# Convolution taps read from the projection's PSUM bank, and the second group's front moved into the first layer's end, in a one-core fp32 Mamba block kernel

## The chip, the cores and the metric

One core of one Trainium2 chip. The metric is the device time of one execution in microseconds. TensorE (PE) does the matmuls, VectorE (DVE) and ScalarE (ACT) the element-wise work from SBUF and PSUM, GpSimd (POOL) element-wise work from SBUF alone, and SyncE (SP) starts the transfers.

## The reference

Three layers run over 2048 tokens of width 256, each with a residual: a feed-forward layer with retrieved experts, a Mamba-2 style attention layer (with a scan over chunks) and the same feed-forward layer again. What the change touches:

```
# attention layer
zxbcdt = u @ W_in.T                       # 512 gate columns z, 640 columns xBC, 8 step sizes dt
xpad = pad(xBC, 3 rows of zeros in front)
conv = sum_k conv_w[:, k] * xpad[:, k:k + L, :]   # 4 taps: each token and the three before it
xBC = silu(conv)                          # x (512), B (64), C (64)
y = ssd_scan(x * dt, A * dt, B, C) + D * x
out = rmsnorm(y * silu(z)) @ W_out.T
# feed-forward layer
queries = (h @ W_q).reshape(2, n, 64)     # scored against two sets of 64 keys
# the 8 best pairs choose among 512 experts; their weights scale expert products,
# a gated hidden layer of 1024 is added
```

## The kernel before

Everything stays in SBUF; tokens lie in 16 tiles of 128. The feed-forward layer (ffn) runs over 4 blocks of 4 tiles, and in a block over 12 units: 8 of the hidden layer, 4 of experts. Matmuls of fp32 precision are made of three passes over a high and a low part of each operand (split3, L1355); ScalarE writes the high part, GpSimd or VectorE the low part. `products(u)` (L1485) fills PSUM banks 0 to 3, ScalarE and VectorE make a product of them, and two units later `accumulate` (L1465) multiplies it into banks 4 and 5. The units of one block run into the next (START is 6). VectorE's routing of the next block, ten parts, is spread over units 6 to 15 by the table PARTS (L599). Its scores come from `raw_scores` (L1454), a ScalarE copy (L969) and `token_scores` (L1459), which transposes them.

The attention layer runs over 8 groups of 2 tiles. Each engine has its own hand-written order (`group` on each), in which the front of the next group (layer norm transposed, projected to five chunks of 128 channels, convolved, decays) is woven into the scan and output of the current one. `project` (L1547) writes a chunk into one of two banks in turn. `conv_in` on ScalarE (L1088) copies three columns of history and the 256 of the bank into the SBUF tile U, applies the last tap and the bias from the bank, and stores the new history; its counter `u` lets VectorE start, and lets TensorE reuse the bank two chunks later. `conv` on VectorE (L764) adds the other three taps from U at L773, in place. Between taps it runs short steps of two chains (step sizes by a series, and the RMS factor). `conv_silu` on ScalarE (L1101) ends a chunk. When the step sizes are known, GpSimd makes two 128x1024 products with the triangle (`scan_in`, L1298), of which TensorE makes the decay sums. GpSimd's `inputs` (L1302) scales the tokens by step sizes and decays.

The front of the first group is computed early, in the last two blocks of the first ffn, by `front_early` and `front_late` on every engine, with banks 6 and 7. After the first layer's last accumulation VectorE's `finished` (L614) adds the residual, and TensorE waits for it ahead of the first group (L1667).

TensorE's order in a group is output of the first tile, `sums` (L1554), projections 3 and 4, `gate` of the next group, transposes of the second tile (`gated_t`), `decay_sums`, `tokens`, output of the second tile. ScalarE's order at the end of a group is `conv_in` 4, the gate's Silu, `conv_silu` 3, the transposed tile's copy, `conv_silu` 4, then the decays, which need another activation table.

At the end of the kernel GpSimd makes the last low part, TensorE accumulates 4 tiles, VectorE adds the residual of 4 tiles, and SP sends the block's 512 KB in one transfer (L378).

## Time and profile before

| | us |
|---|---|
| three timed runs | 735.53, 738.06, 739.01 |
| the profiled execution | 735.64 |
| its span | 733.7 |
| PE busy | 658.1 |
| DVE busy | 558.6 |
| ACT busy | 326.4 |
| POOL busy | 300.6 |

By stage: loading and the first ffn to 251, the attention layer to about 521, the second ffn to the end. Times are microseconds from the start of the span. A row of the timeline has start, duration, engine, line, operation, output and input tiles, shape, count, and in brackets the engine's idle time ahead of it with what ended it. Rows of matmuls overlap by the length of TensorE's pipeline. A line number can be that of a helper: L1346 and L1352 are all plain matmuls and transposes, which are told apart by tiles and shapes.

### The profile page before, as it was taken

Reading aid. Unit: us, or ns where it says so; the run is one execution under the profiler, and the core shown is the slowest. Engines: PE = TensorE matmul, PEld = TensorE weight load, DVE = VectorE, ACT = ScalarE, POOL = GpSimd, SP = SyncE. Lnnn points to the kernel's source line nnn. Section 1 sums busy time; section 2 is a strip of 40 time slices with the busy share of each in tenths; the row PEclk is TensorE's granted clock in tenths of the full one; section 3 lists DMA queues with packets and bytes.
Section 4 is the critical chain, followed back from the end, with each engine's and each line's share of the span. In section 5 each row is a group of like instructions: output and inputs, shape, how many; then the busy total and the mean of one; then the engine's idle time right before and its main releaser. Section 6 shows DMA issues by size and latency. Waiting matters only on the chain.

```text
span 733.7 us, 11945 instructions
## 1 busy us (share of the span) xinstructions
PE 658.1 (90%) x3728; PEld 535.9 (73%) x3728; DVE 558.6 (76%) x1421; ACT 326.4 (44%) x670; POOL 300.6 (41%) x214
## 2 busy tenths in 40 slices
PE   0678999999999988989898989989798999999996
PEld 0557888988889666757575756566587888889886
DVE  4998886797989567777696858785789895876931
ACT  3454423525336435454555555462353524325232
POOL 5255473545625614242323232322035553733632
PEclk9999999999999989999999999998999999999999
DMA  9101000000000000000000000000000000000000
GB/s 342 59 1 66 0 1 1 0 0 1 0 1 1 1 2 0 1 1 1 0 0 0 0 0 0 0 0 1 0 2 1 1 29 0 3 25 0 29 0 29
DMA packets 6276, 11.05 MB, mean 15 GB/s; under 512 B 737, under 2 KB 5089, under 8 KB 5857
## 3 DMA queue, kind: packets, MB, share of 16 engines
q1 hardware_dynamic: 6240, 10.62, 4.0%
q8 instruction: 18, 0.29, 0.2%
q14 instruction: 18, 0.14, 0.1%
HBM read 8.52 MB, written 2.10 MB: 14 GB/s over the span
## 4 chain that ended last, share of the span: by engine, by line
PE 54%; issue 18%; DVE 18%; POOL 7%; ACT 1%; SPq 1%; DVEq 1%; POOLq 0%; ACTq 0%
PE bank L1346 34%; PE bank L1481 15%; PE bank L1352 3%; POOL adiag L1298 3%; POOL work L1306 2%; DVE rs L419 1%; PE bank L1610 1%; POOL work L1310 1%; DVE equal L558 1%; DVE work L464 1%; DVE work L582 1%; DVE equal L555 1%; DVE work L560 1%; DVE workr L679 1%; DVE stats L459 1%
## 5 line engine op out<-in xcount | busy, mean ns | idle before, releaser
L1219 POOL TENSOR_TENSOR workr<-work,workr 128x512 fp32r<-128x512 f32 x64 | 90.4, 1414 | 171.4 <-ACT workr L950 171.4
L1481 PEld LDWEIGHTS bank<-wd,workr 128*128 128x128 f32 x768 | 99.7, 191 | 7.5 <-issue 2.3
L1481 PE MATMUL bank<-wd,workr 128*128 128x256 f32 x768 | 102.9, 283 | 1.6 <-DVE x L620 1.6
L1346 PE MATMUL bank<-workr,wg 128*128 (+1 forms) x384 | 103.0, 403 | 0.9 <-DVE work L582 0.9
L1346 PE MATMUL bank<-workr,wu 128*128 (+1 forms) x384 | 97.5, 389 | 0.0
L773 DVE SCALAR_TENSOR_TENSOR work<-work,small 128x256 f32<-128x256 f32 x120 | 82.9, 691 | 17.0 <-ACT hist L1099 15.1
L950 ACT ACTIVATE workr<-work 128x512 fp32r<-128x512 f32 x64 | 40.4, 631 | 123.6 <-DVE work L582 106.9
L1352 PE MATMUL bank<-cst,work 128*128 128x128 f32 (+1 forms) x400 | 63.6, 283 | 33.7 <-DVE work L464 24.9
L1352 PEld LDWEIGHTS bank<-cst,work 128*128 128x128 f32 (+1 forms) x400 | 47.4, 145 | 61.2 <-issue 43.3
L1346 PEld LDWEIGHTS bank<-workr,wu 128*128 128x128 f32 x384 | 72.1, 188 | 15.4
L1346 PE MATMUL bank<-workr 128*128 128x256 f32 (+2 forms) x432 | 75.6, 319 | 7.4 <-DVE workr L783 5.4
L1346 PEld LDWEIGHTS bank<-workr,wg 128*128 128x128 f32 x384 | 69.3, 190 | 16.9 <-issue 3.9
L582 DVE SCALAR_TENSOR_TENSOR work<-work,bank 128x512 f32<-128x512 f32 x64 | 43.8, 684 | 46.5 <-PE bank L1346 31.3
L1346 PEld LDWEIGHTS bank<-workr 128*128 128x128 f32 x432 | 61.3, 201 | 13.0 <-DVE workr L783 6.7
L1223 POOL TENSOR_TENSOR workr<-work,workr 128x512 fp32r<-128x512 f32 x32 | 42.9, 1342 | 46.2 <-ACT workr L962 46.2
L1231 POOL TENSOR_TENSOR work<-work 128x512 f32<-128x512 f32 x32 | 51.2, 1619 | 8.4 <-DVE work L537 8.4
L1481 PEld LDWEIGHTS bank<-ue,workr 128*128 128x128 f32 x384 | 50.0, 191 | 3.8 <-POOL workr L1223 0.9
L1346 PE MATMUL bank<-workr,de 128*128 (+1 forms) x192 | 52.3, 407 | 0.0
L1481 PE MATMUL bank<-ue,workr 128*128 128x256 f32 x384 | 51.5, 284 | 0.7 <-POOL workr L1223 0.7
L1306 POOL TENSOR_TENSOR work<-work 128x512 f32<-128x512 f32 x16 | 21.4, 1339 | 72.9 <-ACT work L1126 72.9
L944 ACT ACTIVATE work<-bank 128x512 f32<-128x512 f32 x64 | 37.9, 592 | 19.1 <-PE bank L1346 18.9
L1316 POOL TENSOR_TENSOR state<-state,work 64x512 f32<-64x512 f32 x16 | 17.6, 1103 | 69.2 <-PE bank L1346 69.1
(147 smaller groups left out, 1181.8 us busy)
## 6 DMA issues: line engine op xcount, KB each, us to landing
x<-in_u SPq DMA_DIRECT2D x4, 512.0 KB, 6.6
out<-x SPq DMA_DIRECT2D x4, 512.0 KB, 3.0
work<-in_wu SPq DMA_DIRECT2D x1, 1024.0 KB, 5.6
work<-in_wg SPq DMA_DIRECT2D x1, 1024.0 KB, 7.6
work<-in_wd SPq DMA_DIRECT2D x1, 1024.0 KB, 11.6
work<-in_win SPq DMA_DIRECT2D x1, 640.0 KB, 3.5
work<-in_de SPq DMA_DIRECT2D x1, 512.0 KB, 11.0
work<-in_ue SPq DMA_DIRECT2D x1, 512.0 KB, 11.7
```

The costliest lines, as they stand in the source:

```text
L582: v.scalar_tensor_tensor(gu[:, f % 2, :], TG[:, f % 2, :], 2.0, bank[pair("F", f) + 1][:, :], ALU.mult, ALU.mult)\
L773: w = v.scalar_tensor_tensor(dst, U[:, p % 2, k:k + AT], convw[:, c, k:k + 1], dst, ALU.mult, ALU.add)
L944: s.activation(TG[:, f % 2, :], bank[pair("F", f)][:, :], ACT.Silu).then_inc(S["tg"], 1)
L950: s.activation(gus[:, HI, f % 2, :], gu[:, f % 2, :], ACT.Copy).then_inc(S["guh"], 1)
L1219: gp.tensor_tensor(gus[:, LO, n % 2, :], gu[:, n % 2, :], gus[:, HI, n % 2, :].bitcast(fp32), ALU.subtract)\
L1223: gp.tensor_tensor(coefs[:, LO, n % 2, :], coef[:, n % 2, :], coefs[:, HI, n % 2, :].bitcast(fp32), ALU.subtract)\
L1231: gp.tensor_tensor(W[:, g, :].rearrange("p (x j) -> p x j", j=NKEY), ekey[:, g, 0:NKEY].unsqueeze(1).to_broadcast([P, XKEYS, NKEY]), exn[: ...
L1298: gp.tensor_tensor(adiag[g][:, :].rearrange("p (h l) -> p h l", h=NH), tri_incl.unsqueeze(1).to_broadcast([P, NH, P]), a[:, q, g, :].unsqu ...
L1306: gp.tensor_tensor(hb(xdt[:, g, :]), hb(xtok[:, :]), per_head(dt[:, q, g, :]), ALU.mult).then_inc(S["xdt"], 1)
L1346: last = nc.tensor.matmul(out, lhsT, rhs, start=n == 0, stop=n == len(pairs) - 1)
L1352: last = nc.tensor.transpose(o, t, ident[0:n, 0:n])
L1481: last = nc.tensor.matmul(o, lhsT, rhs, start=u % NU == 0 and m == 0 and g % 2 == 0, stop=u == NU - 1 and m == 2, skip_group_check=True)
```

## The change

The normalized and transposed group (hTb) gets four columns ahead of its 256: ScalarE copies them from the end of the group before (zeros for the first). The projection then has 260 columns, and its bank holds every token that the four taps need. U, hist and their copies go; `conv` reads the bank, and the bank is released by its last tap (`conv`) instead of by ScalarE (`u`). The gate of the next group comes behind the decay sums on TensorE, and later on ScalarE. The second group's transposes, step sizes and first projection move into the end of the first ffn. In the ffn the scores are made in token layout at once, the last four routing parts move two units later, and in the last ffn VectorE makes the last low part and the last block's residual and transfer are done in halves. The core of the diff:

```diff
-        hTb = [part("att", 2, KD * AT, split=True)]
+        hTb = [part("att", 2, KD, BACK + AT, split=True)]        # BACK = 4
@@ sync
+            for t in (TILES - GT, TILES - GT // 2):
+                sync.wait_ge(ffn_s[1]["out"], nth(t + GT // 2))
+                sync.dma_start(ov[:, t:t + GT // 2, :], x[:, t:t + GT // 2, :]).then_inc(out_sent, 16)
@@ vector
-            PARTS = {..., 11: (5,), 12: (6,), 13: (7,), 14: (8,), 15: (9,)}
+            PARTS = {..., 11: (5,), 14: (6,), 15: (7,), 16: (8,), 17: (9,)}
+            def lo_of_last(i, S):
+                n = EC - 1
+                dve.wait_ge(S["coh"], nth(i * EC + EC))
+                v.tensor_tensor(coefs[:, LO, n % 2, :], coef[:, n % 2, :], coefs[:, HI, n % 2, :].bitcast(fp32), ALU.subtract)\
+                    .then_inc(S["col_last"], 1)
@@ finished
+                    if halves and g == GT // 2:
+                        dve.wait_ge(S["ecol"], nth(i * EC + EC + 1))
@@ front_late, last unit
                     scan_in(1)
+                    weights_of(1, 0)
+                    lo_of(1, 1)
@@ conv
-                    w = v.scalar_tensor_tensor(dst, U[:, p % 2, k:k + AT], convw[:, c, k:k + 1], dst, ALU.mult, ALU.add)
+                    w = v.scalar_tensor_tensor(dst, ahead[:, BACK - TAPS + 1 + k:BACK - TAPS + 1 + k + AT], convw[:, c, k:k + 1], dst, ALU.mult, ALU.add)
@@ scalar
-                    act.wait_ge(S["rps"], nth(i + 1))
-                    s.activation(rT[:, :], bank[6][:, :], ACT.Copy).then_inc(S["rT"], 1)
+                    s.activation(qblk, qT[:, ds(i * BT, BT)], ACT.Copy).then_inc(S["qblk"], 1)
@@ hi_of
+                s.activation(hTb[q][:, :, :, 0:BACK], before, ACT.Copy).then_inc(S["back"], 1)
@@ conv_in
-                s.activation(U[:, p % 2, 0:TAPS - 1], hist[:, c, :], ACT.Copy).then_inc(S["hist"], 1)
-                s.activation(U[:, p % 2, TAPS - 1:], bank[FRONT_BANK[early] + p % 2][:, 0:AT], ACT.Copy).then_inc(S["hist"], 1)
-                s.activation(hist[:, c, :], bank[FRONT_BANK[early] + p % 2][:, AT - TAPS + 1:AT], ACT.Copy).then_inc(S["u"], 1)
+                s.activation(xB[:, :] if c == CC else xc[q][:, c, :], bank[FRONT_BANK[early] + p % 2][:, BACK:BACK + AT], ACT.Identity,
+                             bias=convb[:, c:c + 1], scale=convw[:, c, TAPS - 1:TAPS]).then_inc(S["u"], 1)
@@ group on ScalarE
                 squares(k + 1, q, 1)
                 if front:
-                    next_gate(f, r, k + 2)       # conv_in 4, gate, conv_silu 3
+                    conv_in(f, r, 4)
+                    conv_silu(f, r, 3)
                 gated_t(k + 1)
                 if front:
+                    gate(k + 2, 0)
                     conv_silu(f, r, 4)
@@ tensor, front_late
+                    pe.wait_ge(att_s["lx"], nth(1))
+                    transposed(1)
+                elif u == NU + 1:
+                    raw_dt(1, 1)
+                    project(1, 1, 0)
@@ token_scores
-                transposes([(cols(bank[7], g), cols(rT, g)) for g in range(GT)]).then_inc(S["rtps"], 1)
+                for g in range(GT):
+                    last = mm(cols(bank[7], g), [(cols(q, g), keys[:, :])])
@@ project
-                pe.wait_ge(S["u"], nth(f * CONVC + (p - 1)))
+                pe.wait_ge(S["conv"], nth(f * CONVC + (p - 1)))
-                mm(bank[FRONT_BANK[early] + p % 2][:, 0:AT], ...
+                mm(bank[FRONT_BANK[early] + p % 2][:, 0:BACK + AT], ...
@@ group on TensorE
+                if not prev:
+                    within(k, q, 0)
+                    pe.wait_ge(ffn_s[0]["out"], nth(TILES))
                 from_before(k, q, 0)
...
                     decay_sums(k + 2, 0)
+                    pe.wait_ge(S["conv"], nth(f * CONVC + 4))
+                    gate(k + 2, r, 0)
                     tokens(k + 2, f, r, 0)
@@ rest_of_front
-                pe.wait_ge(S["u"], nth(f * CONVC + 4))
-                gate(f * AG + 1, q, 0)
```

## Rows read from the trace of the kernel before

**Rows 1.** Windows: stretch, its length, each engine's busy time (count), granted clock, transfers.
```profile
124.00:172.00 48.00, 48.00 (x291) 42.49 (x290) 36.30 (x87) 18.67 (x31) 22.57 (x16) 1.00 0.00 0
...
276.50:311.10 34.60, 32.03 (x173) 22.73 (x173) 26.69 (x68) 18.36 (x50) 10.93 (x8) 0.95 0.00 1
...
345.60:379.30 33.70, 30.14 (x170) 21.69 (x170) 26.55 (x68) 18.05 (x49) 11.31 (x9) 1.00 0.00 0
```

**Rows 2.** Timeline of a middle group's second half, all engines.
```profile
310.84 4.56 DVE L773 SCALAR_TENSOR_TENSOR work<-work,small 128x256 f32<-128x256 f32 x3
311.12 4.00 POOL L1298 TENSOR_TENSOR adiag<-cst,work 128x1024 f32<-128x1024 f32 x2 [4.77 <-DVE work L829]
...
313.20 0.81 PE L1346 MATMUL bank<-work,cst 128*128 128x16 f32 x6 [0.56 <-ACT work L1139]
...
314.85 0.39 ACT L1094 ACTIVATE work<-bank 128x256 f32<-128x256 f32 x1 [1.40 <-PE bank L1346]
315.13 0.56 ACT L1096 ACTIVATE work<-bank,small 128x256 f32<-128x256 f32 x1
...
315.81 1.66 PE L1346 MATMUL bank<-workr 128*128 128x512 f32 x6 [0.28 <-ACT hist L1099]
...
317.75 1.88 PE L1346 MATMUL bank<-adiag,cst 128*128 128x512 f32 x4
...
318.25 0.61 ACT L1113 ACTIVATE work<-bank 128x512 f32<-128x512 f32 x1
...
319.97 0.42 ACT L1105 ACTIVATE work<-work 128x256 f32<-128x256 f32 x1 [0.32 <-DVE work L773]
...
320.44 0.66 PE L1352 MATMUL bank<-cst,work 128*128 128x128 f32 x4 [0.81 <-ACT work L1105]
```

**Rows 3.** Three VectorE lines: count, shortest, median and longest in ns.
```profile
L773 DVE SCALAR_TENSOR_TENSOR work<-work,small x120: 394/485/2006, 221.8 to 489.9; 128x256 f32<-128x256 f32 x120
...
L582 DVE SCALAR_TENSOR_TENSOR work<-work,bank x64: 672/686/691, 40.5 to 710.5; 128x512 f32<-128x512 f32 x64
...
L817 DVE TENSOR_TENSOR work<-work x16: 691/692/694, 269.6 to 515.1; 128x512 f32<-128x512 f32 x16
```

**Rows 4.** Chain of waits around the scores; then the timeline of eight fp32 pieces.
```profile
163.08 2.75 PE bank L1346 x12
...
167.26 3.62 PE bank L1346 x14
171.32 1.43 PE bank L1481 x12
...
308.07 1.05 PE L1607 MATMUL bank<-diagD,work 128*128 128x128 f32 x8
```

**Rows 5.** Timeline, TensorE and VectorE, at the first layer's last two blocks.
```profile
202.64 1.67 PE L1481 MATMUL bank<-wd,workr 128*128 128x256 f32 x12 [1.57 <-DVE x L620]
...
224.08 0.88 PE L1346 MATMUL bank<-workr 128*128 128x256 f32 x6
...
221.15 0.69 DVE L582 SCALAR_TENSOR_TENSOR work<-work,bank 128x512 f32<-128x512 f32 x1 [3.60 <-ACT work L944]
...
225.29 1.59 DVE L773 SCALAR_TENSOR_TENSOR work<-work,small 128x256 f32<-128x256 f32 x1
```

**Rows 6.** Timeline of TensorE behind the first layer.
```profile
252.75 1.12 PE L1346 MATMUL bank<-state,work 64*128 64x512 f32 x2 [1.51 <-DVE x L620]
...
259.21 3.14 PE L1346 MATMUL bank<-workr 128*128 128x8 f32 x13 [2.69 <-DVE workr L783]
...
263.22 3.03 PE L1346 MATMUL bank<-adiag,cst 128*128 128x512 f32 x4
```

**Rows 7.** Timeline of the end, all engines.
```profile
725.72 1.27 POOL L1223 TENSOR_TENSOR workr<-work,workr 128x512 fp32r<-128x512 f32 x1 [1.98 <-ACT workr L962]
...
727.05 1.70 PE L1481 MATMUL bank<-ue,workr 128*128 128x256 f32 x12 [0.70 <-POOL workr L1223]
728.78 1.42 DVE L620 SCALAR_TENSOR_TENSOR x<-bank,x 128x256 f32<-128x256 f32 x4 [3.94 <-PE bank L1481]
730.39 0.38 SPq L378 DMA_DIRECT2D out<-x  x1
```

More of the change, by code:

```diff
@@ L40 @@
 SERIES = 9
+BACK = 4
 def program(nc, A):
@@ L119, in program @@
         gu = part("ffn", 2, BT)
-        rT = part("ffn", BT)
+        qblk = part("ffn", BT)
         rtok = part("ffn", GT, P)
@@ L769, in conv @@
                 dve.wait_ge(S["u"], nth(f * CONVC + (p + 1)))
+                ahead = bank[FRONT_BANK[early] + p % 2]
                 for k in range(TAPS - 2, -1, -1):
@@ L782, in lo_of @@
                 dve.wait_ge(S["h"], nth(f + 1))
-                v.tensor_tensor(hTb[q][:, LO, :], bank[FRONT_BANK[early]][:, :], hTb[q][:, HI, :].bitcast(fp32), ALU.subtract).then_inc(S["hl"], 1)
+                v.tensor_tensor(hTb[q][:, LO, :, BACK:], bank[FRONT_BANK[early]][:, :].rearrange("p (k t) -> p k t", k=KD),
+                                hTb[q][:, HI, :, BACK:].bitcast(fp32), ALU.subtract).then_inc(S["hl"], 1)
             def scan_in(k):
@@ L876, in group @@
                 norm()
-                if front:
+                if front and prev:
                     lo_of(f, r)
@@ L1157, in group @@
                 k, f, r = b * AG + 1, b + 1, 1 - q
-                if front:
+                if front and prev:
                     hi_of(f, r)
-                tokens(k + 1)
-                if front:
+                    tokens(k + 1)
                     sizes(f)
                     conv_in(f, r, 0)
+                elif front:
+                    sizes(f)
+                    conv_in(f, r, 0)
+                    tokens(k + 1)
+                else:
+                    tokens(k + 1)
                 exponents(k + 1, 1)
@@ L1239, in constants, with ffn_block @@
                     gp.tensor_scalar(diagD[:, c, :], ident, dcol[:, c:c + 1], None, ALU.mult).then_inc(prep, 1)
-                gp.memset(hist[:, :, :], 0.0).then_inc(prep, 1)
+                gp.memset(zero[:, :, :, :], 0.0).then_inc(prep, 1)
                 gp.memset(state[:, :], 0.0).then_inc(prep, 1)
-            def ffn_block(i, S, more, first=False, late=(), front=None):
+            def ffn_block(i, S, more, first=False, late=(), front=None, last=False):
                 for u in range(NU):
@@ L1254, in ffn_block @@
                         outer(i + 1, S, (0, 1))
-                lo(NU - 1, i, S)
+                if more or not last:
+                    lo(NU - 1, i, S)
                 if more:
@@ L1471, in accumulate @@
                 else:
-                    pe.wait_ge(S["col"], nth(j * EC + (n + 1)))
+                    if end:
+                        pe.wait_ge(S["col_last"], nth(1))
+                    else:
+                        pe.wait_ge(S["col"], nth(j * EC + (n + 1)))
                     lhs, w, s = coefs, ue, S["ecol"]
@@ L1482, in accumulate @@
                                                 stop=u == NU - 1 and m == 2, skip_group_check=True)
+                    if end and g == GT // 2 - 1:
+                        last.then_inc(s, 1)
                 last.then_inc(s, 1)
@@ L1547, in project @@
             def project(f, q, p, early=False):
-                pe.wait_ge(S["u"], nth(f * CONVC + (p - 1)))
+                pe.wait_ge(S["conv"], nth(f * CONVC + (p - 1)))
+                if p == 0:
+                    pe.wait_ge(S["back"], nth(f + 1))
                 if p == 1:
                     pe.wait_ge(S["tz"], nth(f * AG))
-                mm(bank[FRONT_BANK[early] + p % 2][:, 0:AT], [m for k in range(KD) for m in split3(
+                mm(bank[FRONT_BANK[early] + p % 2][:, 0:BACK + AT], [m for k in range(KD) for m in split3(
                     lambda w: cols(win[:, w, k, :], CORDER[p]), lambda w: hk(q, w, k))]).then_inc(S["pps"], 1)
```

107 lines of the change are left out of this document (54 added, 53 removed).

## Prediction

> **What bounds the kernel now.** The first view is the windows by stage. In a block of the first feed-forward layer (124 to 172 us) TensorE is busy for all 48.00 us while VectorE has 36.30 [rows 1]: that layer is a matmul stream, and only shorter or fewer matmuls, or a removed stall, can help it. In a middle group of the attention layer TensorE is busy 32.03 of 34.60 us, and the granted clock is 0.95 in that group against 1.00 in a later one that takes 33.70 [rows 1]: the same work, about 1 us dearer where part of it ran at 1.2 GHz. The second view is the timeline of one such group, all engines [rows 2]. The reader is to see two things in it. VectorE's three convolution taps of one chunk take 4.56 us from 310.84, during which GpSimd runs its two products of 4.00 us. And TensorE's queue has short holes: 0.56 us ahead of the small sums at 313.20, 0.28 ahead of the gate's matmuls at 315.81, 0.81 ahead of the token transposes at 320.44. The group's other holes, ahead of the state products and of the raw step sizes, stand where the change alters nothing. The third view is the durations by line [rows 3]: a tap has a median of 485 ns and a longest of 2006; a VectorE operation of 512 columns that reads one operand from a PSUM bank has 686 and 691, so it never stretches, though GpSimd works through much of that stage.
>
> **The profiled execution and the median.** The span is 733.7 us and the execution 735.64; the three timed runs have a median of 738.06, 2.4 above it. Differences are worked out on the profile and taken from the median.
>
> **The attention groups.** Removed on ScalarE, for each of five chunks: the 259-column copy into U (two instructions) and the copy into the history. The first tap now waits for one activation of 0.56 us, and no longer for a copy of 0.39 ahead of it [rows 2]. Kept: three taps per chunk, now from a PSUM bank. Added: one small ScalarE copy of 16 columns per group behind the high part; it sits between work that waits for TensorE, and I cost it at nothing (without that cover, some 0.2 us, from the lookback copies of 3 columns that it replaces). The projection has 260 instead of 256 columns, 30 matmuls per group. The gate's six of 512 columns take about 1.5 us [rows 2], so 30 of half that width some 3.8, and 4/256 of it is 0.06 us.
>
> By the rows, a tap from PSUM costs what one from SBUF does: 686 ns with a bank operand against 692 ns with both operands in SBUF, at 512 columns [rows 3]. The Trainium skill, VectorE: DVE Perf Modes, in its op-cost table and its rules for kernel authors, speaks against the change: a PSUM source costs 62 cycles more at the start than an SBUF source, and data that many operations read should be copied from PSUM first; by that the 15 taps of a group would cost about 1 us more of VectorE (an estimate from that page). Here the rows show no such difference, and the sum goes by them.
>
> The stretch of the taps should go: 4.56 - 3 x 0.485 = 3.1 us of VectorE per group. In the kernel before it lies on a path that matters: late taps, late gating, late chunks 3 and 4, late Silu of the last chunk (starts 319.97), which ends the 0.81 us hole [rows 2]. What is late next? TensorE's order is fixed. Projections end at 315.81 - 0.28 = 315.53. Gate matmuls, transposes and decay sums take 320.44 - 0.81 - 315.81 = 3.82 us together [rows 2]. The change puts the gate last of the three, because its bank is now held until VectorE has finished chunk 3. That itself is no wait: chunk 3's activation can start at 314.85 and takes 0.56, three taps take 1.5, so the bank is free at 316.9, and the gate comes at 315.53 + 3.82 - 1.50 = 317.85 (1.50: its 1.66 [rows 2] without the 0.16 by which such rows overlap). The gate's result is complete at 319.5. But ScalarE has the gate's Silu ahead of the last chunk's Silu in its queue: 0.61 (next start after about 0.5) and then 0.42 [rows 2], so the token transposes can start at about 320.5, where they started at 320.44. The holes of 0.28 and 0.81 become one of about 1.1. **VectorE is freed, and TensorE gets nothing**: +0.1 us with the wider projection, for each of seven fronts, rounded to +0.5 us in all. Bounds: all of 1.09 us per group gained (-7.6), and +3 if the longer single hole costs the two full-clock groups their clock (each about 1 us, by 34.60 against 33.70 [rows 1]) and the rest slips slightly.
>
> **The scores.** Per block of a feed-forward layer the product of keys and queries, its copy to SBUF and four transposes become four products straight in token layout. Removed on TensorE: 3.62 - 2.75 = 0.87 us and 171.32 - 167.26 - 3.62 = 0.44 [rows 4]. Added: four fp32 products of 128 by 128, as the eight-piece row that takes 1.05 with its overlap, 0.89 net [rows 4]. So -0.4 per block where TensorE is the bound: two blocks in each layer (in the first block and the next VectorE's routing is the bound), -1.6 us, bounds 0 and -2.5. ScalarE's copy stays, with another source.
>
> **The last block but one of the first layer, and the one behind it.** The late routing parts move two units later. That removes TensorE's wait of 1.57 us for the residual at 202.64 [rows 5], since VectorE then has nothing long ahead of it. But the same routing now stands ahead of the early convolution, and a bank is now released by the last tap, not by a copy. Before, TensorE issues the third projection at 224.08, while the last tap of the first chunk starts at 225.29 and takes 1.59 [rows 5]: to 226.88. After, TensorE comes to that projection at 222.5 and must wait for that tap. The tap is shorter by 1.1; whether VectorE as a whole moves forward with TensorE is open, since it idled 3.60 us for ScalarE at 221.15 [rows 5] and the last routing part comes behind that idle time. If all of it moves forward the tap ends at 224.2, if none does at 225.8: a new stall of 1.7 to 3.3, and 5 if the small step-size operations between the taps collide with GpSimd. I take 2.5. Net +0.9, bounds 0 and +3.4. Queued behind the waiting projection are that unit's successors; VectorE's step for the unit is queued behind the taps.
>
> **The second group begun early.** Its transposes, raw step sizes and first projection move into the end of the first layer, and the diagonal product goes ahead of the wait for the layer's last output. Removed: 1.51 us at 252.75 and 2.69 at 259.21 [rows 6], 4.2 in all. In that hole the clock also falls: raw step sizes, projection and the decay sums (3.03 at 263.22 for what takes 1.88 elsewhere) run at half speed [rows 2, 6]. That is worth some 2.3 us: 263.22 - 259.21 = 4.0 for a stretch of about 2.7 at 2.4 GHz, and about 1 on the sums. New holes: the raw step sizes wait for VectorE's low part (about 0.5 to 1), the decay sums for the state (0.5), the first tile's transposes for VectorE, whose queue from the state product to the gating holds the sums of four tiles, taps, weights and two products (1.6, my estimate from the length of that queue; the kernel before doesn't show this wait). I take 2.9, bounds 0 and the 4.2 removed. So -4.2 + 2.9 = -1.3 if the clock falls again, -3.6 if it doesn't: -2.8.
>
> **The end.** VectorE replaces GpSimd for the last low part: 0.69 [rows 3] instead of 1.27, so the last product starts 0.65 earlier than 727.05 [rows 7]. The two halves are finished and sent separately: half of the 1.42 us of the residual runs beside matmuls, -0.7, and the last transfer is half as large (3.3 us from its issue at 730.39 [rows 7] to the end of the span; between 0 and 0.7 saved). -1.7, bounds -1.3 and -2.1.
>
> **Sum**: +0.5 - 1.6 + 0.9 - 2.8 - 1.7 = -4.7 us. From the median: 738.06 - 4.7 = 733.4.
>
> **Rivals.** (A) The forecast, 733.4, with its own range 730 to 736. (B) The freed VectorE does reach TensorE: ScalarE's two Silus at the end of a group turn out not to be the last to come, and both holes close. For it speaks that the chain before runs through the stretched taps; against it, the order of ScalarE's queue. -7.6 in place of +0.5: 725.3. (C) Slower: taps from PSUM still stretch beside GpSimd, because the accumulator and the scalar still come from SBUF. Then chunk 2's bank is free only at 315.4, the next projection waits for that (+0.6), the gating and chunk 3 (free at 318.2) push the rest, and the token transposes come about 1.2 us later than before in each of seven groups: +8.4 in place of +0.5, 741.3. It decides the sign once a tap beside GpSimd's product takes over 1.3 us. Against it stands that no bank-reading operation exceeded 691 ns [rows 3]. The Trainium skill, SBUF — State Buffer, section Who interferes with whom, says that a VectorE instruction with at most one SBUF input does not contend with GpSimd; the rows agree. (D) Given back: the stall at the third projection is 5 us, and the second group's clock falls again with all new holes at their upper bounds: 738.06 + 0.5 - 1.6 + 3.4 - 0 - 1.7 = 738.7.
>
> **Chances.** A 0.55, B 0.15, C 0.12, D 0.18. The range 727 to 739 takes in A, D and the nearer part of B. This kernel can be told from no change at about 0.5%, 3.7 us. A falls on faster in seven cases of ten (0.39) and otherwise on same; with B, faster 0.54; with D and the rest of A, same 0.33; slower 0.13.
>
> **What the next profile would show.** Taps at about 485 ns without outliers (else C). Groups still near 34.4 us, with one hole of about 1.1 us ahead of the token transposes, released by ScalarE, and none ahead of the gate (a group of 33.4 would mean B). A TensorE wait for a VectorE tap in the first layer's last block, of 2 to 3 us. No wait for the residual at the block before. No 2.7 us hole behind the first layer. An end 1.7 us shorter after the last matmul's predecessor. The forecast is wrong above all if the groups change, since each 0.5 us there counts seven times.

## The result and the profile after

The changed kernel took 727.5 us (median of 4, 722.82 to 731.67) against 736.79 before: a ratio of 0.9876, 95% interval 0.9842 to 0.991, so 9 us faster. The forecast was 733.4, with a range of 727 to 739. One thing is needed to read the numbers: the executions of the changed kernel lie near 723 or near 731.5 us, and their mean granted clocks differ with that, 0.985 to 0.986 against 0.972. The profile below is one at 0.972: 731.67 us, span 729.9, against 735.64 and 733.7 before.

Windows of the changed kernel: a block of the first feed-forward layer, then two whole groups from output product to output product (columns as in [rows 1]).

```profile
124.00:172.00 48.00, 48.00 (x296) 43.03 (x296) 37.89 (x90) 18.64 (x29) 23.24 (x17) 1.00 0.00 0
314.50:348.60 34.10, 30.98 (x168) 22.30 (x168) 24.36 (x69) 16.11 (x35) 10.54 (x8) 0.95 0.00 1
348.60:381.40 32.80, 29.34 (x169) 21.22 (x168) 24.76 (x66) 16.08 (x35) 11.05 (x8) 1.00 0.00 0
```

From output product to output product a group takes 34.1 us where part of it ran at 1.2 GHz, 32.8 where none did. The windows of [rows 1] aren't cut at these products. Cut so, the middle group of the kernel before took 345.15 - 310.69 = 34.46 us and the next one 33.15, and the stretch between a group's own two output products, which holds the waits in question, took 321.96 - 310.69 = 11.27 us:

```profile
310.69 1.95 PE L1346 MATMUL bank<-wo,work 128*128 128x256 f32 x8
321.96 1.99 PE L1346 MATMUL bank<-wo,work 128*128 128x256 f32 x8 [0.40 <-ACT work L1153]
...
345.15 1.95 PE L1346 MATMUL bank<-wo,work 128*128 128x256 f32 x8
```

VectorE and ScalarE have 2 us less each, and TensorE is still the engine that is busy. Timeline of the middle group of the changed kernel, the answer to [rows 2]; its first output product starts at 314.50:

```profile
314.46 1.52 DVE L790 SCALAR_TENSOR_TENSOR work<-bank,small,work 128x256 f32<-128x256 f32 x3
...
314.74 3.75 POOL L1323 TENSOR_TENSOR adiag<-cst,work 128x1024 f32<-128x1024 f32 x2 [4.58 <-DVE work L847]
...
316.61 2.43 DVE L835 TENSOR_TENSOR work<-work 128x512 f32<-128x512 f32 x1
...
317.01 0.81 PE L1371 MATMUL bank<-work,cst 128*128 128x16 f32 x6 [0.56 <-ACT work L1160]
319.19 0.60 PE L1377 MATMUL bank<-cst,work 128*128 128x128 f32 x4
319.27 2.96 DVE L790 SCALAR_TENSOR_TENSOR work<-bank,small,work 128x256 f32<-128x256 f32 x6 [0.23 <-ACT work L1119]
...
319.63 1.88 PE L1371 MATMUL bank<-adiag,cst 128*128 128x512 f32 x4
...
320.95 1.95 PE L1371 MATMUL bank<-workr 128*128 128x512 f32 x6
...
322.93 0.60 ACT L1134 ACTIVATE work<-bank 128x512 f32<-128x512 f32 x1 [1.20 <-PE bank L1371]
323.43 0.41 ACT L1126 ACTIVATE work<-work 128x256 f32<-128x256 f32 x1
...
323.89 0.66 PE L1377 MATMUL bank<-cst,work 128*128 128x128 f32 x4 [0.99 <-ACT work L1126]
...
325.41 1.99 PE L1371 MATMUL bank<-wo,work 128*128 128x256 f32 x8 [0.39 <-ACT work L1174]
```

Three taps beside GpSimd's two products now take 1.52 us, not 4.56. The collision moved to the next VectorE operation, the gating product, which reads two operands from SBUF: 2.43 us here, and 1.73 to 2.43 in each of the seven groups that prepare a next one. On TensorE there is no hole ahead of the gate (320.95), and one of 0.99 ahead of the token transposes: VectorE's six taps are over at 322.23, but ScalarE does the gate's Silu (322.93) before the last chunk's (323.43). The stretch between the output products is 325.41 - 314.50 = 10.91 us. The durations that answer to [rows 3], shortest, median and longest in ns:

```profile
L790 DVE SCALAR_TENSOR_TENSOR work<-bank,small,work x120: 392/484/485, 223.9 to 491.5; 128x256 f32<-128x256 f32 x120
...
L835 DVE TENSOR_TENSOR work<-work x16: 691/694/2426, 273.5 to 514.6; 128x512 f32<-128x512 f32 x16
```

The waits of TensorE by line (total, times, longest), first of the kernel before, then of the changed one:

```profile
PE bank L1352 <- ACT work L1105: 5.6, 6, 1.2
...
PE bank L1346 <- ACT hist L1099: 2.0, 7, 0.3
```

```profile
PE bank L1377 <- ACT work L1126: 6.9, 7, 1.0
...
PE bank L1371 <- DVE work L790: 3.4, 1, 3.4
```

Two kinds of hole, 7.6 us, became one of 6.9, and a new one stands for a tap. That one is in the first layer's last block (timeline; answers to [rows 5]):

```profile
201.64 1.59 PE L1514 MATMUL bank<-wd,workr 128*128 128x256 f32 x12
...
218.74 0.69 DVE L585 SCALAR_TENSOR_TENSOR work<-work,bank 128x512 f32<-128x512 f32 x1 [3.17 <-ACT work L964]
...
222.84 1.12 DVE L576 TENSOR_TENSOR work<-work 128x4 f32<-128x4 f32 x1
223.88 0.47 DVE L790 SCALAR_TENSOR_TENSOR work<-bank,small,work 128x256 f32<-128x256 f32 x1
...
226.53 0.99 PE L1371 MATMUL bank<-workr 128*128 128x260 f32 x6 [3.39 <-DVE work L790]
```

The 1.57 us wait for the residual is gone (201.64). Instead the last routing part (to 223.96) stands between VectorE's idle time and the first tap, and the projection waits 3.39 us. Behind the layer ([rows 6]) and at the end ([rows 7]):

```profile
256.82 2.79 PE L1371 MATMUL bank<-workr 128*128 128x8 f32 x18 [1.01 <-DVE workr L800]
...
274.24 0.66 PE L1377 MATMUL bank<-cst,work 128*128 128x128 f32 x4 [2.41 <-DVE work L835]
...
280.38 1.95 PE L1371 MATMUL bank<-wo,work 128*128 128x256 f32 x8
...
721.64 4.80 PE L1514 MATMUL bank<-ue,workr 128*128 128x256 f32 x36
```

In place of the holes of 1.51 and 2.69 there are two of 1.01 and 2.41, and the last product starts without a wait.

To see where the time went, the run is cut at three steps that TensorE does in every version: the early raw step sizes (18 small matmuls in the first layer's last block), the first output product of attention, and the second layer's query product. Lengths in us, from the starts of these steps in the timeline. The last two columns are runs told of below.

| stretch | before | changed, 731.67 | changed again, 723.62 | taps alone | no early group |
|---|---|---|---|---|---|
| start to early step sizes | 212.95 | 211.87 | 209.81 | 212.32 | 211.03 |
| to the first output product | 63.88 | 68.51 | 63.73 | 65.39 | 68.29 |
| to the second layer's queries | 247.08 | 243.10 | 241.86 | 247.90 | 247.69 |
| to the end | 209.79 | 206.42 | 206.40 | 209.79 | 206.39 |
| span | 733.7 | 729.9 | 721.8 | 735.4 | 733.4 |

In the third row the largest single difference isn't a hole. From the second output product of the seventh group to the first of the eighth, the last, the kernel before takes 20.86 us and the changed one 17.64. A long stretch at 1.2 GHz lies there in the kernel before, and none in the changed one (windows, before first):

```profile
500.00:504.00 4.00, 4.00 (x7) 1.93 (x8) 0.20 (x1) 1.20 (x3) 1.85 (x2) 0.50 0.00 0
```

```profile
500.00:504.00 4.00, 4.00 (x18) 2.17 (x17) 1.05 (x3) 1.75 (x4) 2.43 (x3) 1.00 0.00 0
```

Both profiles of the kernel before have it and all three of the changed kernel lack it. Five of the variants below have it too, the taps alone and the late second group among them, but also three that begin the second group early. What brings it isn't shown.

### The profile page after: what moved, and what is told of

It reads as the page before. It is cut to its first block, busy times and chain, and to the rows that moved or that the text cites. A ratio compares the mean times of both kernels' runs of the same rounds, so it can differ in the third digit from the quotient of the medians.

```text
span 729.9 us, 11853 instructions
## 1 busy us (share of the span) xinstructions
PE 655.4 (90%) x3744; PEld 540.1 (74%) x3744; DVE 534.8 (73%) x1422; ACT 310.4 (43%) x556; POOL 296.4 (41%) x213
## 4 chain that ended last, share of the span: by engine, by line
PE 57%; issue 17%; DVE 16%; POOL 6%; ACT 1%; SPq 1%; DVEq 1%; POOLq 0%; ACTq 0%
PE bank L1371 36%; PE bank L1514 16%; PE bank L1377 3%; POOL adiag L1323 2%; POOL work L1331 2%; PE bank L1645 1%; POOL work L1335 1%; DVE work L467 1%; DVE rs L421 1%; DVE work L585 1%; PE bank L1642 1%; DVE workr L695 1%; DVE work L573 1%; DVE stats L462 1%; SPq L349 1%
## 5 line engine op out<-in xcount | busy, mean ns | idle before, releaser
L1243 POOL TENSOR_TENSOR workr<-work,workr 128x512 fp32r<-128x512 f32 x64 | 99.7, 1559 | 172.8 <-ACT workr L970 172.8
L1377 PE MATMUL bank<-cst,work 128*128 128x128 f32 (+1 forms) x368 | 58.1, 282 | 36.0 <-DVE work L467 25.1
L1377 PEld LDWEIGHTS bank<-cst,work 128*128 128x128 f32 (+1 forms) x368 | 42.8, 144 | 57.6 <-issue 41.7
L1371 PE MATMUL bank<-workr 128*128 128x260 f32 (+2 forms) x432 | 77.0, 322 | 7.1 <-DVE workr L800 3.7
L1371 PEld LDWEIGHTS bank<-workr,wg 128*128 128x128 f32 x384 | 70.8, 195 | 16.0 <-DVE work L585 3.4
L585 DVE SCALAR_TENSOR_TENSOR work<-work,bank 128x512 f32<-128x512 f32 x64 | 43.7, 683 | 50.8 <-PE bank L1371 22.2
L790 DVE SCALAR_TENSOR_TENSOR work<-bank,small,work 128x256 f32<-128x256 f32 x120 | 57.2, 481 | 14.5 <-ACT work L1119 12.3
L1247 POOL TENSOR_TENSOR workr<-work,workr 128x512 fp32r<-128x512 f32 x31 | 41.4, 1335 | 46.2 <-ACT workr L982 46.2
L1331 POOL TENSOR_TENSOR work<-work 128x512 f32<-128x512 f32 x16 | 21.4, 1337 | 73.7 <-ACT work L1147 73.7
L594 DVE SCALAR_TENSOR_TENSOR work<-work,bank 128x512 f32<-128x512 f32 x32 | 22.0, 686 | 34.3 <-ACT work L976 32.1
```

Of the source, the lines that this page charges most:

```text
L585: v.scalar_tensor_tensor(gu[:, f % 2, :], TG[:, f % 2, :], 2.0, bank[pair("F", f) + 1][:, :], ALU.mult, ALU.mult)\
L594: v.scalar_tensor_tensor(coef[:, c % 2, :], TP[:, c % 2, :], 2.0, bank[pair("E", c) + 1][:, :], ALU.mult, ALU.mult)\
L790: w = v.scalar_tensor_tensor(dst, ahead[:, BACK - TAPS + 1 + k:BACK - TAPS + 1 + k + AT], convw[:, c, k:k + 1], dst, ALU.mult, ALU.add)
L1243: gp.tensor_tensor(gus[:, LO, n % 2, :], gu[:, n % 2, :], gus[:, HI, n % 2, :].bitcast(fp32), ALU.subtract)\
L1247: gp.tensor_tensor(coefs[:, LO, n % 2, :], coef[:, n % 2, :], coefs[:, HI, n % 2, :].bitcast(fp32), ALU.subtract)\
L1331: gp.tensor_tensor(hb(xdt[:, g, :]), hb(xtok[:, :]), per_head(dt[:, q, g, :]), ALU.mult).then_inc(S["xdt"], 1)
```

## Experiments

All of these kernels compute the whole of the reference.

**The changed kernel again, twice, and the kernel before again.** No edit.

> The changed kernel once more, for more executions with their granted clocks. Its times so far lie in two heaps, about 723 us at a mean granted clock of 0.985 and 731.5 us at 0.972, and the profile is of the second. Theory 1: the heaps differ by TensorE's clock alone. Span times (1 - clock) is 20.4 us for the second and 10.1 to 10.8 us for the first, a difference of 9.6 to 10.3 us where the spans differ by 8.2 to 8.9. More executions fall on the same line (about 6.5 us per 0.01 of clock), and if the profile is of the first heap, the attention groups without a stretch below full clock keep their period of 32.8 us from output product to output product, and what is missing is the stretches at 1.2 GHz (about 1.3 us a group). Rival 2: VectorE's relief (24 us less busy) reaches TensorE in those executions: then a group without a slow stretch takes clearly less than 32.8 us, 32.0 or under, and the spans leave the line.

> The changed kernel unchanged, beside the three others on their chip, for the comparison and for a third profile of it. Theory 1: its times fall again into heaps near 723 and 731.5 us, median about 728; its first layer's end and the stretch to the first output product are 21.4 us long without a slow stretch and 24 to 25 with one; the groups' stretch between output products is 10.9 us throughout. Rival 2: the heaps belong to the chip of the day: then one heap only.

> The kernel before, for its own executions with their granted clocks: 735.6 us at 0.976 is known, the others (735.0 to 739.0) have no clock beside them. Theory 1: they too lie on a line of about 6.5 us per 0.01 of clock, and at an equal clock of 0.976 the changed kernel is 5 to 7 us shorter (733.7 against some 727 us of span). Rival 2: the kernel before has no execution above 0.98 whatever its work, and at equal clock the two differ by the forecast's 4.7 us or less; the rest of the 9 us is the clock alone.

The changed kernel: 728.41 us (723.11 to 735.12), ratio 0.9877 [0.9834, 0.992], and the other time 728.53 (723.2 to 732.82), 0.9875 [0.9826, 0.9923], on another chip. Of the 16 executions six lie within 0.5 us of 723.3 and six within 0.3 of 731.5; the other four are 725.42, 725.84, 732.82 and 735.12. So the two values don't belong to one chip (rival 2 of the second text falls). The kernel before: 736.34 (735.32 to 738.12), ratio 0.9993 [0.9979, 1.0007], profiled at a clock of 0.974. Theory 1 of the third text, one line of time against mean clock, doesn't hold: in the executions of the kernel before timed with these runs, spans at 0.971 alone reach from 733.1 to 736.5. Its rival 2 nearly does. None of more than 70 executions of the kernel before has a clock above 0.979, while seven of the changed kernel's 16 have 0.985 or 0.986. Where both have 0.971 to 0.974, the changed kernel's spans are 729.4 to 729.9 and the median of the kernel before is 734.5, about 5 us more. The rest of the difference between the medians comes with the quick executions.

The profile at 723.62 us lacks the stretches at 1.2 GHz in these windows; it has one at 41 to 46 us instead, and one in each of four groups. Changed kernel first, then the repeat:

```profile
56.00:60.00 4.00, 4.00 (x10) 3.09 (x10) 2.72 (x9) 1.91 (x4) 1.39 (x2) 0.50 0.00 0
228.00:232.00 4.00, 4.00 (x14) 3.19 (x13) 2.23 (x8) 1.54 (x4) 1.28 (x1) 0.61 0.00 0
276.00:280.00 4.00, 4.00 (x26) 4.00 (x25) 3.86 (x12) 1.88 (x5) 1.26 (x1) 0.63 0.00 0
```

```profile
56.00:60.00 4.00, 4.00 (x25) 3.56 (x24) 3.83 (x10) 2.35 (x4) 1.82 (x2) 1.00 0.00 0
228.00:232.00 4.00, 4.00 (x29) 3.72 (x28) 2.65 (x10) 1.08 (x2) 0.46 (x1) 1.00 0.00 0
276.00:280.00 4.00, 3.95 (x26) 3.26 (x27) 3.39 (x5) 2.28 (x7) 1.23 (x1) 1.00 0.01 2
```

Same instructions, same holes (timeline of the repeat):

```profile
224.47 0.98 PE L1371 MATMUL bank<-workr 128*128 128x260 f32 x6 [3.38 <-DVE work L790]
...
268.99 0.66 PE L1377 MATMUL bank<-cst,work 128*128 128x128 f32 x4 [2.41 <-DVE work L835]
...
273.54 1.95 PE L1371 MATMUL bank<-wo,work 128*128 128x256 f32 x8
```

The stall is 3.38 us there too, yet TensorE stays at 2.4 GHz behind it and behind the layer. From the last expert product's end to the first output product it takes 273.54 - 252.16 = 21.4 us; in the profile above 280.38 - 255.80 = 24.6; before, 276.83 - 251.24 = 25.6. The stretch between the output products of a group is 10.9 us in both (11.40 once in the repeat, where a slow stretch lies across it). So these two profiles differ by the clock and not by waits; rival 2 of the first text falls. 6.8 of the 8.1 us between the two spans are gathered before the first output product.

**The taps alone.** The kernel before with this, and the lookback and the gate's place as in the diff:

```diff
-   w = v.scalar_tensor_tensor(dst, U[:, p % 2, k:k + AT], ...
+   w = v.scalar_tensor_tensor(dst, ahead[:, BACK - TAPS + 1 + k:BACK - TAPS + 1 + k + AT], ...
```

> The kernel before with the taps from the bank, the lookback columns and the gate last, and nothing else of the change: routing parts, scores, the first group and the end are as before. Theory 1, from the traces so far: VectorE's relief reaches TensorE in part. From output product to output product within a group the kernel before takes 10.6 to 11.7 us by the group (the hole ahead of the token transposes is 0.15 to 1.18), the changed kernel 10.9 in every one; so seven of them shrink by 2.5 us in all, the rest of a group (23.2 with a slow stretch, 21.9 without) stays, and the early convolution brings its stall: a bank is freed by a tap, not by a copy, but with the routing two units earlier it is 1 us or less. Time: 2 us under before at the same clock. Rival 2, the forecast: the one hole costs what the two did, 11.3 us in every group, time as before or 0.5 us more. Rival 3: what is gained in the groups is due to the second group begun early or to the scores, and not to the taps: then the groups are 11.3 us here too.

737.18 us (733.49 to 739.28), ratio 1.0003 [0.9975, 1.0031]. Timeline:

```profile
202.01 1.67 PE L1496 MATMUL bank<-wd,workr 128*128 128x256 f32 x12 [1.57 <-DVE x L629]
...
224.52 0.98 PE L1358 MATMUL bank<-workr 128*128 128x260 f32 x6 [0.94 <-DVE work L783]
...
311.89 1.95 PE L1358 MATMUL bank<-wo,work 128*128 128x256 f32 x8
...
322.80 1.99 PE L1358 MATMUL bank<-wo,work 128*128 128x256 f32 x8 [0.40 <-ACT work L1167]
```

Each group's stretch from output product to output product is 10.91 us (322.80 - 311.89), as theory 1 said; the seven together are 76.3, before they were 79.0. The whole attention stage is no shorter, though (247.90 against 247.08): two groups that the kernel before ran wholly at full clock, the third and the sixth, now have a slow stretch. Windows of the third of the repeated kernel before, then of the taps alone:

```profile
364.00:372.00 8.00, 7.55 (x49) 5.64 (x48) 4.69 (x22) 4.13 (x10) 2.59 (x3) 1.00 0.00 0
```

```profile
364.00:372.00 8.00, 7.84 (x43) 5.78 (x44) 4.85 (x22) 3.48 (x6) 2.11 (x2) 0.79 0.00 0
```

The sixth has 1.00 and 0.79 likewise, at 468 to 476 us. From these groups' second output product to the next group's first it takes 23.59 us instead of 21.89 and 23.21 instead of 21.55, 3.4 us in all: more than the 2.7 that the holes gave. Rival 3 falls, and the forecast (rival 2) has the time but not the reason. The stall at 224.52 tells what the routing's delay costs by itself: with the old places 1.57 + 0.94 = 2.51 us, with the new ones 3.39. It loses 0.9 us.

**The second group begun late.** Only this part undone, on all engines; on TensorE:

```diff
-   pe.wait_ge(att_s["lx"], nth(1))
-   transposed(1)
-   elif u == NU + 1:
-       raw_dt(1, 1)
-       project(1, 1, 0)
```

> The changed kernel with its second group begun where it was before, behind the last output of the first layer. Theory 1: from the last expert product of the first layer to the first output product of attention the changed kernel takes 21.4 us where the clock stays up and 24.6 where it falls; without the early begin the holes of 1.5 and 2.7 us come back, with the clock's fall behind them, and it takes 25.6 us, always. So 1 us longer than the changed kernel's slower executions in that stretch and 4.2 longer than its quicker ones; less 0.6 us of transposes that move back out of the layer's end. Rival 2: the early begin does nothing at all by itself, and the quick executions are quick for their clock at the start of the layer alone: then quick executions at 723 us are seen here too.

735.72 us (729.92 to 737.42), ratio 0.9973 [0.9941, 1.0004]. Timeline:

```profile
256.08 1.12 PE L1361 MATMUL bank<-state,work 64*128 64x512 f32 x2 [1.51 <-DVE x L634]
...
263.01 2.75 PE L1361 MATMUL bank<-workr 128*128 128x8 f32 x18 [1.58 <-DVE workr L798]
```

The holes are back, the second smaller than 2.69, and from the last expert product (ends 254.57) to the first output product (279.32) it takes 24.75 us: 0.15 more than with the early begin where the clock falls, so theory 1's 1 us isn't there, and 3.4 more than where it doesn't. No execution is near 723 us (rival 2 falls). By the ratios to the kernel before, 0.9973 and 0.9877, the part is worth 1%, 7 us. The profile shows where it lacks time: the attention stage is 247.69 us against 243.10, with seven groups below full clock for a while where the changed kernel has five, and 3.2 of the 4.6 us are the last group's (20.88 against 17.64). The waits in those groups are the same. That the early begin itself keeps the clock up there isn't shown: there is one profile, and three variants with the early begin have the slow last group too.

**ScalarE's order.** In each group:

```diff
-   gate(k + 2, 0)
    conv_silu(f, r, 4)
+   gate(k + 2, 0)
```

> The changed kernel with two of ScalarE's instructions in each group exchanged: the Silu of the last convolution chunk goes ahead of the gate's Silu. Theory 1: the order on ScalarE is what holds TensorE ahead of the token transposes. Then their wait of 0.99 us goes to 0.1 or less, the wait of the output product for the chunk decays grows from 0.40 to about 1.0 (the gate's Silu, 0.6 us, now lies between), and the stretch from one output product to the next shrinks from 10.9 to 10.5 us: 7 groups x 0.3 to 0.4 = 2 to 2.8 us shorter than the changed kernel at the same clock. Rival 2: VectorE's last taps are what is late: then the wait only changes its name, and the time stays within 0.5 us.

730.4 us (726.85 to 732.84), ratio 0.9899 [0.987, 0.9929]. Timeline:

```profile
322.39 0.66 PE L1377 MATMUL bank<-cst,work 128*128 128x128 f32 x4
...
324.76 1.56 PE L1371 MATMUL bank<-wo,work 128*128 128x256 f32 x6 [1.24 <-ACT work L1174]
```

The 0.99 us is gone, so ScalarE's order held it and VectorE was long done (rival 2 falls). The wait for the decays grew from 0.40 to 1.24, and the stretch is 10.6 us instead of 10.9. The time shows nothing of it by itself: this profile has a slow stretch in the last group too, at 496 to 508 us, which the changed kernel hasn't.

**VectorE's order in the first layer's last block but one.** First the taps ahead of the routing's last part:

```diff
+   ahead = first and u == NU + 5
+   if ahead:
+       first(u)
    if more:
        for part in PARTS.get(u, ()):
            routing(i + 1, S, part)
-   if first:
+   if first and not ahead:
        first(u)
```

> The changed kernel with one order on VectorE turned, once in the run: in the last-but-one block of the first mixture layer the taps of the first chunk come ahead of the last part of the routing instead of behind it. Theory 1: TensorE's stall of 3.39 us at 226.5 (projection 2 waits for the taps) is VectorE's order alone. Then it goes, the stretch at a clock of 0.61 behind it goes too, and the first layer ends 3.4 to 5 us earlier; the run is 3 to 5 us shorter at the same clock. Rival 2: the routing's last part is needed as urgently: pushed back by 2.6 us, it makes TensorE's first selection products of the last block wait as long, and the time stays within 1 us.

728.02 us (725.71 to 730.7), ratio 0.9872 [0.9844, 0.9901]. Theory 1 holds for the stall and not for the gain: projection 2 starts at 222.13, almost at once, and projection 3 then waits for the second chunk's taps, behind the routing:

```profile
229.26 0.99 PE L1374 MATMUL bank<-workr 128*128 128x260 f32 x6 [1.95 <-DVE work L793]
```

3.39 became about 2.1, and a stretch at 1.2 GHz stands behind that wait as well (230 to 234 us): order alone moves the wait. With the routing one unit earlier in that block as well (parts 6 to 9 at units 13 to 16):

> The changed kernel with two orders on VectorE turned in the last-but-one block of the first mixture layer alone: the taps of the first chunk ahead of the routing's last part (as in conv_first, where the stall of 3.39 us became 0.19 and the next projection waited 1.95 for the second chunk's taps), and routing parts 6 to 9 one unit earlier than in the changed kernel, one later than before. Theory 1: VectorE has too much queued between its residual and the taps of chunk 2; a part that goes ahead of the residual (1.2 us operations, 3.7 us in all) fits under the time in which VectorE waits for ScalarE there (3.17 us idle at 218.7). Then both waits go, the residual's wait of 1.57 us comes back by 0 to 1, and the layer ends 2 to 3.4 us earlier than in the changed kernel at the same clock. Rival 2: the residual's wait comes back by 1.57 or more, and nothing is won over conv_first (1.3 us).

730.88 us (721.33 to 732.07), ratio 0.9892 [0.9826, 0.9959]. The waits are 0.72 and 2.56, 3.3 in all, though one of the four executions is the shortest of any run. Rival 2 is right that nothing is won, though its cause, the residual's wait, isn't seen.

**Fillers in TensorE's holes.** Matmuls whose result nobody reads:

```diff
+   def fill(n, out, lhsT, rhs):
+       for _ in range(n):
+           mm(out, [(lhsT, rhs)])
...
+   fill_ffn(10, 6)
    products(2, 0, S, True)
```

> The changed kernel with matmuls that compute nothing (their result is overwritten unread) in TensorE's holes: 10, 6 and 8 of 512 columns at the three waits at the entry of each mixture layer (3.0, 3.3 and 2.4 us long), and in each attention group 3 ahead of the state products (hole of 0.7 to 1.4) and 4 ahead of the token transposes (hole of 0.99), about 0.25 us each. Theory 1: the clock falls behind holes, and the two heaps of times differ by which holes it falls behind. With the holes filled the stretches below full clock at 56 to 72 us and in the groups (3 us at 1.2 GHz, 1.35 us lost in each of five) go, groups take 32.8 us each, and the times come to one heap at a clock of 0.985 or more, 715 to 722 us. Rival 2: the clock falls after much work rather than after holes: then the fillers bring more or longer stretches at 1.2 GHz, a clock under 0.97, and times of 730 us and more. Rival 3: the fillers end later than what they wait beside, and each adds up to 0.3 us a group with the clock as it was.

> The changed kernel, its orders as they are, with the fillers at the entries of the mixture layers and 10 more inside the stall of 3.39 us in the first layer's last block. Theory 1: the slow stretch at 224 to 232 us and the longer one behind the layer (256 to 282) follow from that hole; filled, both are absent, and from the last decay sums of the layer to the first output product of attention it takes 27.6 us as in the quick executions, instead of 30.8 to 33.2. Rival 2: the slow stretch behind the layer belongs to the holes there or to nothing that a filler at 226 us touches; then it is there as before, 30.8 us or more.

With fillers at the entries and in the groups: 733.31 us (729.0 to 737.81), ratio 0.9956 [0.9927, 0.9984]. With fillers at the entries and in the stall: 730.85 (726.34 to 735.0), 0.9935 [0.9909, 0.9961]. Both are slower than the changed kernel. Windows of the first, then of the second:

```profile
56.00:60.00 4.00, 4.00 (x26) 3.55 (x25) 3.83 (x10) 2.22 (x4) 1.70 (x2) 1.00 0.00 0
300.00:304.00 4.00, 4.00 (x13) 2.73 (x13) 1.92 (x10) 1.14 (x3) 0.98 (x1) 0.57 0.00 0
```

```profile
228.00:232.00 4.00, 4.00 (x29) 3.72 (x28) 2.64 (x11) 1.08 (x2) 0.46 (x1) 1.00 0.00 0
256.00:260.00 4.00, 4.00 (x22) 4.00 (x20) 0.00 (x0) 0.09 (x1) 0.00 (x0) 0.50 0.00 0
```

At the first layer's entry theory 1 holds: the three profiles with fillers there (the third is told of below) have no stretch below full clock from 30 to 80 us, and each of the eleven without has one or more. In the stall it isn't shown: the clock stays up behind the filled one, but so it did behind the unfilled one of the repeat. In the groups it doesn't hold: the hole ahead of the token transposes is filled, the one ahead of the state products too but for some 0.3 us in two groups, and the slow stretches stand at 300, 332, 400, 436 and 468 us as before. Three holes of 0.4 to 0.6 us in each group were left open and aren't ruled out. Behind the layer the time at 1.2 GHz, some 7 us in the changed kernel, is 17 us in the first (255 to 273) and 10 in the second (255 to 266): rival 2 of both texts, for that place. The fillers needn't have caused that, as the first run with VectorE's order turned has 14 us there without any. At the second layer's entry two of the three with fillers still have a slow stretch, which begins at the query product, ahead of the fillers. So filling the holes took the slow stretches away at the first layer's entry; elsewhere the cause stays open.

**Both turned orders together**, without fillers and then with those at the entries:

> The changed kernel with both turned orders: the last convolution chunk's Silu ahead of the gate's Silu on ScalarE, and the first chunk's taps ahead of the routing's last part on VectorE. By the stages already seen alone: output product to output product 10.6 us instead of 10.9 in seven groups (-2.1 us), the stall of 3.39 us replaced by waits of 2.1 (-1.25 us). Theory 1: the two add up, and at the same clock the run is 3.3 us shorter than the changed kernel; median 725 us, quick executions at 719 to 720. Rival 2: what is won in holes is given back in slow stretches of TensorE, as in the run with both fillers: then the median stays within 1 us of the changed kernel's, 728, with more stretches below full clock.

> The same with matmuls that compute nothing in the three waits at the entry of each mixture layer (10, 6 and 8 of 512 columns), and none in the attention groups. With these the kernel entered the first layer's steady part at 77.6 us without a slow stretch before it, where the changed kernel had 2.3 us of loss there in one execution and none in another. Theory 1: that loss is gone for good, and the run is 1 to 2 us shorter than without the fillers, with less spread. Rival 2: the slow stretch only comes later (it came at 253 to 275 us, 5 us of loss, with the fillers of the run before): then it is 2 us or more longer than without them.

725.11 us (722.0 to 730.98), ratio 0.9856 [0.9816, 0.9896], and 725.42 (724.65 to 729.75), 0.9857 [0.9824, 0.989]. Beside 728.53 for the changed kernel in the same comparison the first is 3.4 us shorter, about the 3.3 expected, and the quickest median of all; the intervals overlap. The quick executions of 719 to 720 us that the text expected didn't come: the shortest is 722.0, at a mean clock of 0.978 where the changed kernel's have 0.985. The fillers add nothing to the median.

## Why the prediction was right, and where it wasn't

The sign and the range held; the size did not: 4.7 forecast, 8 to 9 measured. That the median of 727.5 lies inside the range is luck: no execution took that time, two of the four lie below the range at 723 and two inside it at 731.5. By its steps:

- **Taps from the bank**: 484 ns, none over 485. Right, and rival C falls with it. The Trainium skill, VectorE: DVE Perf Modes, offers in its rules for kernel authors to copy PSUM to SBUF first where many operations follow. The trace shows no gain in that for these taps: 484 ns from PSUM, 485 from SBUF [rows 3].
- **The contention goes**: for the taps only. It moved to the gating product, 692 to 2426 ns. The Trainium skill, SBUF — State Buffer, section Who interferes with whom, says that a VectorE instruction with two SBUF inputs contends with a GpSimd instruction that reads SBUF; the trace agrees on both lines. The forecast had used only the half of that rule that frees the taps.
- **One hole of about 1.1 us released by ScalarE, none ahead of the gate**: 0.99, right to the place and cause, which the exchange of the two Silus shows.
- **"TensorE gets nothing", +0.5 us: the step that failed.** The seven stretches went from 79.0 to 76.5 us, -2.5. The holes lost only 0.7 (7.6 to 6.9). The other 1.8 is in the matmuls between: in a middle group 11.27 - 0.56 - 0.28 - 0.81 - 0.40 = 9.22 us of work before (from output product to output product, less the four holes in it), 10.91 - 0.56 - 0.99 - 0.39 = 8.97 after. Rows of TensorE overlap where one follows the other, and not across a hole: the decay sums take 1.88 ahead of a hole [rows 2] and 1.32, from 319.63 to 320.95, where the gate follows. The forecast counted 3.82 - 1.50 = 2.32 us for transposes and decay sums, from rows with the hole behind them, and so put the gate 317.85 - 313.20 = 4.65 us behind the small sums. The two take 320.95 - 319.19 = 1.76, and the gate came 320.95 - 317.01 = 3.94 behind. Two stops became one, 0.25 us a group, and the forecast priced only the idle time. The exchange of the Silus bears it out: there 0.99 and 0.40 became 1.24, 0.15 less, and the stretch shrank by 0.3. The marks that the forecast had set, 34.4 us a group or 33.4 for rival B, couldn't tell this: at the same clock the groups lost 0.35 us.
- **The scores**, -1.6: undersized. The second layer's stretch from queries to last selection transposes went from 721.49 - 523.91 to 719.81 - 523.48, -1.25 us, in three blocks of 0.4, not two: the layer's first block gains as well. The first layer fits that: up to the early step sizes the kernel before and the repeat of the changed one, with one slow stretch each, differ by 3.1 us, and 1.57 of it is the residual's wait.
- **The routing shift and the early taps**, +0.9: undersized. The 1.57 went, the new wait is 3.39 where 2.5 was taken, just above the 3.3 for the case in which VectorE doesn't move forward: net +1.8.
- **The second group begun early**, -1.3 if the clock falls again and -3.6 if not: by the profiles -1.0 and -4.2, less 0.6 for four small transposes that now lie inside the layer, -0.4 and -3.6. So it is right where the clock stays up, and oversized where it falls; undone alone, at a fallen clock, the part showed 0.15 us less the 0.6, nothing. New holes 1.01 + 2.41 for the 2.9 taken.
- **The end**, -1.7: from the last selection transposes to the end 733.7 - 721.49 = 12.21 and 729.9 - 719.81 = 10.09, -2.1, the bound.

With these sizes, and the first layer's scores taken as the second's, the steps make -2.5 - 2.5 + 1.8 - 2.1 and -0.4 or -3.6: -5.7 or -8.9 us. The spans of the two profiles differ from the one before by -3.8 and -11.9. The rest is time at 1.2 GHz, which the forecast's sum had weighed in one place only. In the quicker profile it is the 3.2 us of the last group. In the slower one these are outweighed by longer slow stretches at the first layer's entry (2.1 us against the quicker profile), behind the new stall (1.6) and in one more group (1.7). And a slow stretch in a group, about 1 us in the forecast by windows that aren't cut at the products, is 34.46 - 33.15 = 1.3 us or more. Rival B's time came nearest to the median, but its mechanism didn't come: ScalarE still held the hole. How far the early begin's 7 us are its own doing stays open, and so does what decides which of two executions with the same holes is slowed.

## What to carry to other kernels

A hole on TensorE cost here its idle time and the overlap of the matmuls on either side, so merging two holes paid although their sum hardly changed. When one engine is relieved, ask which queue order is late next and look for the exchange of two lines there: here two exchanges shortened the stretches that they touch by 3.3 us, and the medians differ by 3.4, though the intervals overlap. A gain of a few holes can be taken back by the clock: compare stretches at the same granted clock first, and trust a total only over many executions.

## What the runs showed of the hardware

- The same program with the same 3.38 us stall ran on at 2.4 GHz in one execution and at 1.2 GHz for part of 228 to 232 us (0.61) in another; spans differ by 8.1 us for that and its like.
- Matmuls that fill holes kept the clock up at the first layer's entry: no stretch at 1.2 GHz from 30 to 80 us in three profiles with them, one or more in each of eleven without. In the attention groups the same slow stretches, of 1.3 to 1.7 us of loss each, returned with the two longest holes of a group filled or nearly so and three of 0.4 to 0.6 us left open.
- A VectorE product of 512 columns with two SBUF operands went from 692 to 2426 ns beside GpSimd's products, while taps of 256 columns with one operand in a bank stayed at 485, where with both in SBUF they had taken up to 2006.
- Where one group of matmuls follows another, the rows on TensorE overlap: the decay sums took 1.32 us with the gate behind them and 1.88 ahead of a wait.
